# MLP of a three-block kernel: the W1 product as three float32r products of high and low parts

**Profiler page.** One profiled execution on the slowest core, in us unless ns is written; L12 is line 12 of the kernel. 1 busy time (PEld: TensorE's weight loads), 2 busy tenths in 40 slices (PEclk: granted clock), 3 DMA queues, 4 the chain that ended last, 5 costly groups with the idle time before them and its releaser, 6 DMA issues. The chain is left out here.

```text
span 2473.6 us, 42475 instructions
## 1 busy us (share of the span) xinstructions
PE 2144.9 (87%) x16632; PEld 1392.3 (56%) x16632; DVE 2005.4 (81%) x2384; ACT 1297.6 (52%) x2834; POOL 1015.1 (41%) x513
## 2 busy tenths in 40 slices
PE   8999967787787776666999978999999999999998
PEld 7877512231242221114777747777777777777776
DVE  4426799998989999994877757888888888888886
ACT  3337667767857764541232335555555555555552
POOL 1103789988989999980110001111111111111111
PEclk9999989998999999997999989999999999999999
DMA  7769332223121221103332224232222323333332
GB/s 236 247 193 260 92 70 36 42 51 75 20 53 19 37 42 23 20 12 97 109 96 77 77 65 79 76 78 72 69 69 73 78 76 95 93 88 86 86 78 60
DMA packets 299431, 204.44 MB, mean 83 GB/s; under 512 B 201696, under 2 KB 279008, under 8 KB 294624
## 3 DMA queue, kind: packets, MB, share of 16 engines
q1 hardware_dynamic: 286816, 151.39, 25.2%
q0 software_dynamic: 8704, 33.56, 3.7%
q10 hardware_dynamic: 3712, 16.78, 2.8%
HBM read 133.76 MB, written 67.90 MB: 82 GB/s over the span
## 5 line engine op out<-in xcount | busy, mean ns | idle before, releaser
L285 DVE TENSOR_TENSOR att_av<-att_att,att_v2ps 128x2816 f32<-128x2816 f32 (+2 forms) x288 | 776.0, 2752 | 37.8 <-PE att_bank L464 34.9
L285 POOL TENSOR_TENSOR att_av<-att_att,att_v2sb 128x1280 f32<-128x1280 f32 x256 | 744.8, 2931 | 54.4 <-PE att_bank L464 49.6
L464 PE MATMUL att_bank<-att_av,att_w 128*32 128x512 f32 x4096 | 551.8, 623 | 221.0 <-DVE att_av L285 191.8
L464 PEld LDWEIGHTS att_bank<-att_av,att_w 128*32 128x32 f32 x4096 | 135.1, 111 | 576.3 <-issue 283.9
L1681 DVE SCALAR_TENSOR_TENSOR mb_cv<-mb_bank,mb_cw,mb_cv 128x504 f32<-128x504 f32 (+2 forms) x480 | 343.2, 731 | 126.5 <-ACT mb_cv L1504 121.6
L630 ACT ACTIVATE att_ev<-att_bank 128x512 f32<-128x512 f32 x512 | 297.5, 595 | 272.0 <-PE att_bank L464 225.9
L1324 POOL TENSOR_TENSOR mb_rstd<-mb_ms,mb_neghalf 128x4 f32<-128x4 f32 x32 | 32.2, 1008 | 795.6 <-DVE mb_ms L1725 795.6
L1385 PE MATMUL mb_bank<-mb_xT_hi,dt_win_hi 128*128 128x512 f32 x576 | 242.0, 420 | 36.8 <-DVE mb_cv L1681 35.4
L1443 PE MATMUL mb_bank<-mb_wf,mb_y 128*128 128x256 f32 x1024 | 247.0, 389 | 0.9 <-DVE mb_y L1721 0.9
L1385 PE MATMUL mb_bank<-mb_xT_lo,dt_win_hi 128*128 128x512 f32 x576 | 229.2, 398 | 0.0
L1385 PE MATMUL mb_bank<-mb_xT_hi,dt_win_lo 128*128 128x512 f32 x576 | 229.1, 398 | 0.0
(11 more groups left out here) (182 smaller groups left out, 3328.3 us busy)
## 6 DMA issues: line engine op xcount, KB each, us to landing
att_xin<-in_x SPq DMA_DIRECT2D x32, 512.0 KB, 4.5
qk_t<-att_qk POOLq DMA_DIRECT2D x16, 1024.0 KB, 5.0
v<-att_vs POOLq DMA_DIRECT2D x16, 1024.0 KB, 5.5
mixed_t<-att_ev SPq DMA_DIRECT2D x1024, 8.0 KB
mb_dAb<-dA_rows SPq DMA_DIRECT2D x32, 512.0 KB, 5.9
mb_dAb<-dA_cols SPq DMA_DIRECT2D x32, 512.0 KB, 5.7
att_q<-qk_t ACTq DMA_DIRECT2D x8, 1024.0 KB, 10.8
att_kb<-qk_t ACTq DMA_DIRECT2D x64, 128.0 KB, 8.4
```

The lines of the kernel that those rows point to most:

```text
L285: return eng.tensor_tensor(av[t % 2][:, :, d0:d1, :], a.unsqueeze(2).broadcast_to((P, 2, d1 - d0, N)), v2.unsqueeze(1).broadcast_to((P, 2, ...
L464: mm = pe.matmul(bank[r % NB][s * M:(s + 1) * M, :], w[i // WB % 2][:, i % WB, s, :], av[r // 2 % 2][:, i % 2, s * STRIP_D:(s + 1) * STRIP ...
```

**Timings so far.**

| what | value |
|---|---|
| time, median of 3 runs (lowest, highest) | 2471.05 us (2468.98, 2473.85) |
| the profiled execution: time, span | 2475.43 us, 2473.6 us |
| mean granted TensorE clock | 0.971 |
| busy share of the span: TensorE, vector engine, ScalarE, GpSimd | 87%, 81%, 52%, 41% |
| W1 products (L907), 256 records, each 592 ns | first 1148.8 us, last 1451.6 us |
| loads of W1 and W2: issued, time to landing | 1122.55 and 1124.33 us, 9.9 us |
| GpSimd on 128 x 1152 float32: copy to float32r, subtraction to float32r | 1790 ns, 2679 ns |
| first hT: copied by ScalarE; next Wo | 1141.24 to 1142.69 us; 1142.84 us |
| activation table loads of ScalarE in the MLP | 1283 ns each |

**Reference program.**

```python
attn_out = out.reshape(B, N, N, E) @ Wo
h = x_in + attn_out
h = _layer_norm(h, ln_agg_g, ln_agg_b)
mlp = jax.nn.relu(h @ W1 + b1) @ W2 + b2      # W1: 256 x 512, W2: 512 x 256
h = mlp + h
return _layer_norm(h, ln_out_g, ln_out_b)
```

**Change tried.** hT and W1 are each kept as two float32r tiles, the value rounded to float32r (hi) and the rest (lo). The W1 product becomes hi x hi + lo x hi + hi x lo in one bank: 24 float32r products a chunk in place of 8 float32 products. ScalarE's copy writes hT's high part. The vector engine subtracts it from the bank for the low part, between its two W2 halves of the chunk before (for the first chunk, after front). TensorE's Wo and W1 wait for the low part. GpSimd splits W1 once, and TensorE waits for that ahead of the first round of chunks.

```diff
-        hT = [sb(f"hT{u}", [P, KT, CHUNK]) for u in range(2)]
+        hT = {n: [sb(f"hT{u}_{n}", [P, KT, CHUNK], F32R) for u in range(2)] for n in ("hi", "lo")}
+        w1_ = {n: sb(f"w1_{n}", [P, KT, F], F32R) for n in ("hi", "lo")}
...
@@ gpsimd
             pool.memset(wdt[:, :, :], 0.0).then_inc(wdt_zeroed, 1)
+            pool.wait_ge(w_loaded, 32)
+            for k in range(KT):
+                pool.tensor_copy(w1_["hi"][:, k], w1[:, k]).then_inc(w1_split, 1)
+            pool.wait_ge(w1_split, KT)
+            for k in range(KT):
+                pool.tensor_tensor(w1_["lo"][:, k], w1[:, k], w1_["hi"][:, k], ALU.subtract).then_inc(w1_split, 1)
...
@@ tensor, times_wo
-                need(pe, hT_ready, 2 * c)
+                need(pe, hT_lo_ready, 2 * c)
...
@@ tensor, mlp
-                pe.wait_ge(hT_ready, 2 * c + 2)
+                pe.wait_ge(hT_lo_ready, 2 * c + 2)
...
-                    for k in range(KT):
-                        mm = pe.matmul(HID_[m][:, :], w1[:, k, m * P:(m + 1) * P], hT[u][:, k, :],
-                                       start=(k == 0), stop=(k == KT - 1))
+                    for n, (k, xn, wn) in enumerate([(k, xn, wn) for k in range(KT) for xn, wn in SPLIT]):
+                        mm = pe.matmul(HID_[m][:, :], w1_[wn][:, k, m * P:(m + 1) * P], hT[xn][u][:, k, :],
+                                       start=(n == 0), stop=(n == 3 * KT - 1))
...
             turn_h(0, 0)
             pe.wait_ge(w_loaded, 32)
+            pe.wait_ge(w1_split, 2 * KT)
...
@@ scalar, copy_hT
-                    act.activation(hT[u][:, k, :], WO_[k][:, :], ACT.Copy).then_inc(hT_ready, 1)
+                    act.activation(hT["hi"][u][:, k, :], WO_[k][:, :], ACT.Copy).then_inc(hT_hi_ready, 1)
...
@@ vector
+            def low_of_hT(c, u):
+                if c < NCHUNK:
+                    for k in range(KT):
+                        dve.wait_ge(hT_hi_ready, 2 * c + k + 1)
+                        dve.tensor_tensor(hT["lo"][u][:, k, :], WO_[k][:, :], hT["hi"][u][:, k, :], ALU.subtract)\
+                            .then_inc(hT_lo_ready, 1)
+
             def back(c, u):
...
                     dve.tensor_tensor(hb[u][:, s, :], OUT_[half][:, :].rearrange("p (t e) -> p t e", t=2),
                                       hb[u][:, s, :], ALU.add).then_inc(w2_added, 1)
+                    if half == 0:
+                        low_of_hT(c + 1, 1 - u)
...
             front(0, 0)
+            low_of_hT(0, 0)
             for c in range(NCHUNK):
```

More of the change, by code:

```diff
@@ L766, in block_mlp @@
         f_chain, b_chain = sem("f_chain"), sem("b_chain")
-        h_ready, h_turned, hT_ready = sem("h_ready"), sem("h_turned"), sem("hT_ready")
+        h_ready, h_turned, hT_hi_ready, hT_lo_ready = sem("h_ready"), sem("h_turned"), sem("hT_hi_ready"), sem("hT_lo_ready")
+        w1_split = sem("w1_split")
         hid_done, hid_ready, w2_done, w2_added = sem("hid_done"), sem("hid_ready"), sem("w2_done"), sem("w2_added")
```

**After the run.** New time over old: 0.9961, so close to no change.

| | before | after |
|---|---|---|
| median (lowest to highest), 6 runs each | 2470.78 us (2468.98 to 2473.85) | 2462.14 us (2458.85 to 2464.31) |
| profiled span | 2473.6 us | 2457.1 us |
| attention: start to first MLP instruction | 1117.02 us | 1113.70 us |
| MLP: to the first instruction of the third block | 357.30 us | 344.63 us |
| third block | 999.3 us | 998.8 us |

The ratio is 0.9961, interval 0.9949 to 0.9972: 0.39% faster, 9.6 us of 2470.78 (6.9 to 12.6). The two traces place 12.7 us in the MLP and 0.5 us in the third block. The remaining 3.3 us of the 16.5 between the spans lie in the attention block, whose code is the same. A turn of h is its transpose on TensorE; the time from one turn to the next is the time of a chunk.

The account below looks back on a forecast made before the run. TensorE was taken to bound the MLP's chunks, 19.86 us each; 15 us net from steady chunks, less some 4 us in table-load and softplus chunks and 0.7 in the first, was summed as 10 us faster: 2461 us, range 2454 to 2468.

Parts of the forecast that it names:

- cheaper products on the bounding engine: W1 on TensorE: 24 float32r products take 5.6 us against 6.9, freeing 1.3 us a chunk, 20 us over 16 chunks.
- small costs given back: Two vector subtractions a chunk, about 0.69 us each, delay Wo by 0.1 us; ScalarE's root costs perhaps 0.2 more.
- The cost of the split at Wo: Wo needs both subtractions, ready 2.6 to 2.7 us after the turn; Wo started at 2.60, so 0.1 us lost.
- the slower case: Low parts come late behind the vector engine's LayerNorm, holding Wo up 1.6 us every chunk: 2476 us; slower 0.04.
- Net gain of a steady chunk: Steady MLP chunk: 0.95 us net after the losses at Wo and ScalarE's root, 15 us in all.
- ScalarE's root ahead of the third ReLU: ScalarE takes the LayerNorm's root before the third ReLU; as W2 comes sooner, perhaps 0.2 us lost a chunk.
- half a microsecond of slack: Vector engine in a chunk: its slack shrinks to about half a microsecond after the change.
- The disturbed chunks: MLP chunks with table loads (1.28 us each) and softplus pieces give back some 4 us.
- The first chunk: Its subtractions give back 0.7 us; GpSimd's W1 split, about 4 us, should end just before TensorE wants it.

**Why the prediction was right, and where its steps were off.**

The forecast was 2461 us, 10 us faster, by cheaper products on the bounding engine with small costs given back. Measured: 2462.14 us against 2470.78, a ratio of 0.9961 (0.9949 to 0.9972).

**Main cause.** The MLP's W1 product is TensorE work, and TensorE set the pace of the MLP, 19.86 us a chunk without a gap. Replacing 8 float32 products (16 records, 0.43 us apart) by 24 float32r products (0.23 us apart) is what made the kernel faster. With the whole split kept and the products put back to float32, the chunk took 20.04 us and the kernel 1.0024 times the time before (1.0013 to 1.0035); with the float32r products the same chunk takes 18.70. That is 1.34 us a chunk from the products, where the prediction, from the third block's 0.234 us a product, had 1.3. The Trainium skill, "FP8 and Floating Point Precision", section "TensorE Precision Notes", says that true float32 makes four passes through the array. The trace comes near that if a float32r product counts as one pass: a float32 product costs 0.86 us here (two records of 0.43), which is 3.7 times 0.23.

**The cost of the split at Wo: right.** The prediction put 0.1 us a chunk there, as the low part of h would be ready just when TensorE gets to Wo. Wo starts 2.70 us after the turn of h, before 2.60. The two subtractions take 1.29 us of the vector engine (forecast 1.4) and lie in a wait that it had for W2. So the slower case, Wo held up by 1.6 us in every chunk, did not come.

**Net gain of a steady chunk: 1.16 us, forecast 0.95.** The forecast took 0.2 off for ScalarE's root ahead of the third ReLU. In a steady chunk of the changed kernel TensorE does not wait there; of the 0.18 us that the split costs (20.04 against 19.86 with float32 products) 0.1 is the later start of Wo, and the rest is Wo itself, 3.69 us in place of 3.62.

**What bounds the MLP after the change: only half seen.** The prediction left the vector engine half a microsecond of slack. In fact the change brings TensorE's work, which still shows no gap in a steady chunk, down onto a loop through the other engines that is as long: second W2 addition, second LayerNorm, the next chunk's addition and statistics, the root, the third and fourth ReLU, W2, turn. With only two of the three products (a third of W1's work left out) the interval stayed at 18.70 us, TensorE waited for the ReLU 19.6 us in 13 waits, and the kernel took 2459.1 us (0.9963 of the time before, where the changed kernel takes 0.9961), not the 2433 expected of it if TensorE still set the pace. The kernel before has this floor too: its second interval from turn to turn, in which TensorE has no work yet on the result of an earlier chunk, is 18.70 us before and after the change, with TensorE waiting 0.18 and 1.39 us for the third ReLU, and so it gained nothing. With the root moved behind the fourth ReLU as well, the interval fell to 18.00 (one run), where TensorE waits for the vector engine; so the loop closed over the root's place in ScalarE's order.

**The disturbed chunks: right in size, wrong in cause.** The prediction gave back 4 us in chunks with table loads and softplus pieces. About that came: of the 15 intervals from turn to turn of the changed kernel, numbers 5, 8, 12, 13 and 14 exceed 18.70 by 1.28, 1.53, 0.79, 0.32 and 0.66, together 4.6 us. But 2.8 of them are intervals 5 and 8, in which GpSimd splits the third block's weight beside the vector engine: four tensor_scalar that take 1.38 us took 2.38 and 2.78. With the second of these splits moved to the tail, interval 8 fell from 20.23 to 18.85, while interval 5, whose split was not moved, stayed at 20.00. For interval 5 the cause is argued from the same slowed instruction, not shown by a run. In the kernel before only an addition was slowed (2.05 and 2.07 us in place of 1.22), no tensor_scalar, and its intervals there were 19.86 as elsewhere. Only 1.8 us belong to the softplus chunks, most of it to the vector engine's pieces in 12 and 14. The table loads of ScalarE cost almost nothing: interval 6 holds two of them, of 1.28 us each, and lasts 18.70, and interval 13 with two lasts 0.32 longer.

**The first chunk: one cost missed.** The prediction had 0.7 us for the first subtractions (measured: Wo 3.48 us after the first turn, before 2.75) and took GpSimd's split of W1 for free as it ends before TensorE wants it. It did end in time, 1134.55 us, but the LayerNorm beside it was slowed: from the end of the second addition to the first turn 10.48 us, before 7.95. With that split held back until h was ready the stretch took 7.94. That is no free gain, as TensorE then waited 1.97 us for the split. The total of the start (23.07 and 23.24 us) hides this, because in the second trace the first Wo began earlier after the block's start (6.36 us, before 7.88) and took less (5.55 us, before 6.51), so that the second addition ended 12.76 us after the start, before 15.12.

**The sum.** By the traces the MLP is 12.7 us shorter: 11.5 in the intervals, 1.35 behind the last turn, less 0.17 at the start. Of the 11.5, twelve intervals gave 1.16 each less the 4.6 above, the first 1.14, the second nothing and the last 1.02. The forecast of 10 us lies between the 12.7 and the 9.6 us of the ratio. That it came so close is in part luck: a steady chunk gave 0.2 us more than forecast, the second interval gave nothing, and the 2.5 us lost beside GpSimd in the first LayerNorm, which are not in the forecast's sum, were nearly made good in this trace by an earlier start. What makes the timed gain smaller than the 12.7 is open: the attention block, not touched, lasted between 1113.70 and 1117.02 us in the six profiled kernels, and 12.7 lies just beyond the edge of the interval for the timed gain (6.9 to 12.6 us).

**What to carry to other kernels.**

A float32 product on a bound TensorE can be turned into three float32r products for about 0.8 of its time, if the engines that make the parts have a wait to put them in. Before counting on more from the same engine, follow the loop through the other engines for one chunk: here the next limit lay at 18.70 us, where the change landed, and leaving out a further third of W1's work was worth nothing. Work on GpSimd is not free because it ends in time; look at what the vector engine does beside it, and whether that has slack.

**What the runs showed of the hardware that was not expected.**

GpSimd slows some vector instructions and not others. Beside its copies and subtractions to float32r, four tensor_scalar of 128x256 in SBUF took 2.38, 2.78 and 2.99 us in place of 1.38, and a tensor_tensor of 128x1024 with two SBUF inputs 2.05 to 3.70 in place of 1.22. Instructions with one input in a PSUM bank kept their time:

```profile
1214.36 1.28 DVE L1069 TENSOR_TENSOR mlp_hT_lo<-mlp_bank,mlp_hT_hi 128x512 fp32r<-128x512 f32 x2
1214.81 5.30 POOL L848 TENSOR_TENSOR dt_win_lo<-mlp_win,dt_win_hi 128x1152 fp32r<-128x1152 f32 x2
1216.27 1.41 DVE L1036 BATCH_NORM_STATS2 mlp_stats<-mlp_hb 128x6 f32<-128x256 f32 x4
1218.85 2.38 DVE L1046 TENSOR_SCALAR mlp_o<-mlp_hb,mlp_mv,mlp_rstd 128x256 f32<-128x256 f32 x4
```

In this stretch of the changed kernel GpSimd's subtractions run from 1214.81 to 1220.11 us; the subtraction from a bank and the statistics, with one SBUF input, take what they take alone (1.29 and 1.41 us), the tensor_scalar does not. One of the four carries it all, 1.41 us where the others take 0.40, and it ends at 1220.26 us, 0.15 after GpSimd's subtraction. In the chunk of 20.23 us it is again one of the four, 1.81 us long, and it ends 0.15 after GpSimd's subtraction; the addition that took 3.70 us ends 1.08 after it. So these rows look like an instruction held until GpSimd's running one is done, not like one that runs slower throughout. The Trainium skill, "GPSIMD Engine Reference", section "Key points", says that GpSimd shares its SBUF interfaces with VectorE, with contention for VectorE instructions in a 2-port perf mode or with two SBUF inputs. The rows agree for the two-input additions (3.70 us for one that takes 1.22), and for the tensor_scalar they show the slowing but not the mode.
